# The second layernorm's rows on ScalarE with folded vectors, and the scaling of k's softmax on GpSimd

### Which function is being tuned?

```python
sa, ca, ga, sb, cb, gb = six vectors of 256 for each of the 8 batches
h = layernorm(x) * (1 + ca) + sa
x = x + ga * attention(h)          # linear attention with softmax of q and of k over each head, 16 heads of 32
h = layernorm(x) * (1 + cb) + sb   # the second layernorm
x = x + gb * ffn(h)

# attention: k = softmax(k) ; ... ; out = ln(silu(p) * o @ W_out)
# ffn(h):
weights = h @ router_w + router_b  # one number for a row
# the 127 rows of the largest weights go through rope attention and an MLP, times their weight;
# every other row comes out as it is, so for it x + gb * h
```

### What does the change do?

The softmax scaling of k goes from VectorE to GpSimd, behind the gate's product. The second layernorm's rows are normalized by ScalarE, as x times rstd plus a shift that GpSimd makes; VectorE's two passes go. The vectors are folded once at the start: (1+cb)*gb, sb*gb and (1+cb)*router_w. So VectorE's router product reads the normalized rows, one slot later, and a constant (sb times router_w, plus the bias) is added for each batch. GpSimd's output takes three passes in place of two, one slot later, ahead of the gate's product. The power of the second layernorm and z's low half move behind the update of the state. The load of the expert part's vectors is issued one slot earlier, the load of the tail's vectors is split in two, and the expert part normalizes its gathered rows in the same way.

```diff
+            def x_scale(t):
+
+                pool.wait_ge(var4, t + 1)
+                after(pool, xn_ready, t)
+                step(pool.tensor_tensor(x_shift[:], mv[:, 3, 0:1], minus[:], ALU.mult))
+                link(pool.tensor_tensor(rs[:, 3:4], mv[:, 3, 1:2], nhalf[:], ALU.pow))
+                pool.tensor_tensor(x_shift[:], x_shift[:], rs[:, 3:4], ALU.mult).then_inc(rstd4, 1)
+
+            def put_out(b, i):
+
+                t = b * NT + i
+                if i == 0:
+                    pool.wait_ge(mod_o_loaded, (b + 1) * 16)
+                pool.wait_ge(x1_ready, t + 1)
+                if t >= 2:
+
+                    pool.wait_ge(out_stored[(i - 2) % 4], fourth(b, i - 2) if i >= 2 else fourth(b - 1, i - 2 + NT))
+                step(pool.tensor_tensor(ob[:, i % 2, :], x1[:, i % 4, :], mod_b[:, 4, :], ALU.add))
+                pool.wait_ge(xn_ready, t + 1)
+                link(pool.tensor_tensor(xa[:], xn[:], mod_b[:, 3, :], ALU.mult))
+                pool.tensor_tensor(ob[:, i % 2, :], ob[:, i % 2, :], xa[:], ALU.add).then_inc(ob_ready, 1)
...
+                if t >= 2:
+                    put_out(b if i >= 2 else b - 1, (i - 2) % NT)
...
+                if not (last and i == NT - 1):
+                    k_scale(t + 1, (i + 1) % 2)
...
-                if tail:
-                    power(rs[:, 3:4], mv[:, 3, 1:2], var4, t, rstd4)
...
                 if ahead:
                     z_scale(t + 3)
-                    z_low(t + 3)
...
+                if ahead:
+                    z_low(t + 3)
+                if tail:
+                    x_scale(t - 1)
                 hook(4 * i + 2)
-                if tail:
-                    pool.wait_ge(h2_ready, t)
-                    if i >= 3 or not first:
-
-                        pool.wait_ge(out_stored[(i - 3) % 4], fourth(b, i - 3) if i >= 3 else fourth(b - 1, i - 3 + NT))
-                    link(pool.tensor_tensor(ob[:, (i - 1) % 2, :], h2[:], mod_b[:, 4, :], ALU.mult))
-                    pool.tensor_tensor(ob[:, (i - 1) % 2, :], ob[:, (i - 1) % 2, :], x1[:, (i - 1) % 4, :],
-                                       ALU.add).then_inc(ob_ready, 1)
+
+            def k_scale(t, par):
+
+                pool.wait_ge(k_rec_ready, t + 1)
+                heads = k_e[par].rearrange("p (h d) -> p h d", d=HD)
+                pool.tensor_tensor(heads, heads, k_rec[:, :, None].to_broadcast([P, H, HD]), ALU.mult
+                                   ).then_inc(k_scaled, 1)
...
+            def x_norm(t, n):
+
+                act.wait_ge(rstd4, t + 1)
+                after(act, ob_ready, t)
+                after(act, w_ready, t)
+                act.activation(xn[:], x1[:, n, :], ACT.Identity, bias=x_shift[:, 0:1], scale=rs[:, 3:4]
+                               ).then_inc(xn_ready, 1)
...
                     z_high(t + 3)
+                if not (first and i == 0):
+                    x_norm(t - 1, (i - 1) % 4)
...
-            def softmax_kb():
-                step(dve.reciprocal(k_rec[:], k_sum[:]))
-
-            def softmax_kc(par):
-                dve.tensor_tensor(k_heads[par], k_heads[par], k_rec[:, :, None].to_broadcast([P, H, HD]), ALU.mult
-                                  ).then_inc(k_scaled, 1)
+            def softmax_kb(t):
+                after(dve, k_scaled, t)
+                dve.reciprocal(k_rec[:], k_sum[:]).then_inc(k_rec_ready, 1)
...
-            def tail_f():
+            def tail_f(t):
+                after(dve, rstd4, t)
                 aggregate(3, 2, var4)
 
-            def tail_g(b, i):
-                dve.wait_ge(var4, b * NT + i + 1)
-                step(dve.scalar_tensor_tensor(h2t[:], x1[:, i % 4, :], mv[:, 3, 0:1], mod_b[:, 2, :], ALU.subtract,
-                                              ALU.mult))
-
-            def tail_h(b, i):
-                t = b * NT + i
-                dve.wait_ge(rstd4, t + 1)
-                after(dve, ob_ready, t)
-                dve.scalar_tensor_tensor(h2[:], h2t[:], rs[:, 3:4], mod_b[:, 3, :], ALU.mult, ALU.add
-                                         ).then_inc(h2_ready, 1)
-
-            def tail_i(b, i):
-                dve.wait_ge(h2_ready, b * NT + i + 1)
-                step(dve.tensor_tensor_reduce(wj[:], h2[:], rw_row[:], 1.0, 0.0, ALU.mult, ALU.add, w_all[:, i:i + 1]))
+            def tail_i(t):
+
+                dve.wait_ge(xn_ready, t + 1)
+                dve.tensor_tensor_reduce(wj[:], xn[:], mod_b[:, 2, :], 1.0, 0.0, ALU.mult, ALU.add,
+                                         w_all[:, t % NT:t % NT + 1]).then_inc(w_ready, 1)
...
+                if t >= 2:
+                    tail_i(t - 2)
...
-                    sync()
-                    fl(dve.tensor_scalar(wf[:], w_all[:], rb_col[:, 0:1], None, ALU.add))
+                    dve.wait_ge(mod_f_loaded, (b + 1) * 16)
+                    fl(dve.tensor_tensor_reduce(fj[:], mod_f[:, 2, :], rw_row[:], 1.0, 0.0, ALU.mult, ALU.add,
+                                                w_const[:, 0:1]))
+                    fl(dve.tensor_scalar(w_const[:], w_const[:], rb_col[:, 0:1], None, ALU.add))
+                    dve.wait_ge(w_ready, (b + 1) * NT)
+                    fl(dve.tensor_scalar(wf[:], w_all[:], w_const[:, 0:1], None, ALU.add))
...
-                    dve.wait_ge(mod_f_loaded, (b + 1) * 16)
-                    dve.wait_ge(s["frstd"], b + 1)
-                    fl(dve.scalar_tensor_tensor(fj[kk, :], x1s[kk, :], fmv[kk, 0:1], mod_f[kk, 0, :], ALU.subtract,
-                                                ALU.mult))
-                    fl(dve.scalar_tensor_tensor(hs[kk, :], fj[kk, :], frs[kk, 0:1], mod_f[kk, 1, :], ALU.mult,
-                                                ALU.add))
-                    fl(dve.tensor_tensor_reduce(fj[kk, :], hs[kk, :], rw_row[kk, :], 1.0, 0.0, ALU.mult, ALU.add,
+                    dve.wait_ge(s["fnorm"], b + 1)
+                    fl(dve.tensor_tensor_reduce(fj[kk, :], hn[kk, :], mod_f[kk, 0, :], 1.0, 0.0, ALU.mult, ALU.add,
                                                 ws[kk, 0:1]))
-                    fl(dve.tensor_scalar(ws[kk, 0:1], ws[kk, 0:1], rb_col[kk, 0:1], None, ALU.add))
-
+                    fl(dve.tensor_scalar(ws[kk, 0:1], ws[kk, 0:1], w_const[kk, 0:1], None, ALU.add))
+                    fl(dve.tensor_tensor(hs[kk, :], hn[kk, :], mod_f[kk, 1, :], ALU.mult))
+                    fl(dve.tensor_tensor(hs[kk, :], hs[kk, :], mod_f[kk, 2, :], ALU.add))
```

More of the change, by code:

```diff
@@ L76, in adaln_kernel @@
     FC = F // P
-    NMOD = 7
+    NMOD = 10
     assert HD == QUAD and DC == 2 and G == 4 and E == 512 and NT == 8 and F == 1024
@@ L164, in adaln_kernel @@
         mod_b = sb("mod_b", [P, 5, D])
-        mod_f = sb("mod_f", [P, 3, D])
+        mod_f = sb("mod_f", [P, 4, D])
         xt = sb("xt", [P, NT, D])
@@ L200, in adaln_kernel @@
         x1 = sb("x1", [P, 4, D])
-        h2t = sb("h2t", [P, D])
-        h2 = sb("h2", [P, D])
+        xn = sb("xn", [P, D])
+        xa = sb("xa", [P, D])
+        x_shift = sb("x_shift", [P, 1])
+        w_const = sb("w_const", [P, 1])
+        f_shift = sb("f_shift", [P, 1])
         wj = sb("wj", [P, D])
@@ L265, in adaln_kernel @@
         w_junk2 = g3
-        modr = qkt[:].rearrange("p a g t -> p (a g t)")[:, 0:NMOD * D].rearrange("p (n d) -> p n d", n=NMOD)
+        modr = bigf[:, 0:NMOD * D].rearrange("p (n d) -> p n d", n=NMOD)
         ang, kq = (t[:].rearrange("p (n h) a d -> p n (h a d)", n=2)[:, :, 0:8 * PT] for t in (rA, rB))
@@ L291, in adaln_kernel @@
         mod_a_loaded = sem("mod_a_loaded")
-        mod_b_loaded = sem("mod_b_loaded")
+        mod_b_loaded, mod_o_loaded = sem("mod_b_loaded"), sem("mod_o_loaded")
         mod_f_loaded = sem("mod_f_loaded")
@@ L306, in adaln_kernel @@
         scores_done, probs_a, probs_b = sem("scores_done"), sem("probs_a"), sem("probs_b")
-        v_proj = sem("v_proj")
+        v_proj, k_rec_ready = sem("v_proj"), sem("k_rec_ready")
         kb_psum, k_nat_ready = sem("kb_psum"), sem("k_nat_ready")
@@ L312, in adaln_kernel @@
         var3, rstd3, xb_ready, y_used = sem("var3"), sem("rstd3"), sem("xb_ready"), sem("y_used")
-        x1_ready, rstd4, h2_ready = sem("x1_ready"), sem("rstd4"), sem("h2_ready")
+        x1_ready, rstd4, xn_ready = sem("x1_ready"), sem("rstd4"), sem("xn_ready")
+        w_ready = sem("w_ready")
         var4 = sem("var4")
@@ L319, in adaln_kernel @@
         names = ("wf_ready wbc_psum wbc_ready rank_ready rmin_ready rmin_psum ge_ready pre_psum onehot_ready idx_psum "
-                 "idx_ready x1s_loaded mrow_loaded trig_loaded trig_stored fvar frstd fms frms hn_ready mT_psum mT_ready "
+                 "idx_ready x1s_loaded mrow_loaded trig_loaded trig_stored fvar frstd fnorm fms frms hn_ready mT_psum mT_ready "
                  "msel_psum hnT_psum hnT_ready msel_ready ang_ready trig_ready qkv_psum rope_ready vf_ready "
@@ L395, in load_mod_b, with load_mod_o @@
             def load_mod_b(b):
```

(74 more changed lines are left out.)

### What does the profiler show before the change?

The page is one execution under the profiler, slowest core; times in us unless marked ns, Lnnn a source line. Parts: engine busy times, 40 slices in busy tenths (PEclk is TensorE's granted clock), DMA queues, the critical chain, the costliest instruction groups (busy, mean ns, idle before and its releaser), DMA issues. The chain is left out here.

```text
span 1693.5 us, 43647 instructions
## 1 busy us (share of the span) xinstructions
PE 1356.9 (80%) x17544; PEld 911.3 (54%) x17544; DVE 1304.0 (77%) x3017; ACT 660.8 (39%) x1286; POOL 771.1 (46%) x1138
## 2 busy tenths in 40 slices
PE   3388998788888798788988888798987889797344
PEld 1155555466555565466654665465654655465233
DVE  6589899777988789777997779877897879875421
ACT  2433445243523445243433345234442435333211
POOL 3444554643554344643555354633546345633210
PEclk8599999899988999898988989899988998998656
DMA  6000011100111001100101001100101001100000
GB/s 203 30 8 23 27 36 39 43 24 14 45 19 44 17 21 39 39 27 11 48 16 47 14 20 43 34 26 17 49 15 40 20 23 43 31 17 11 26 16 4
DMA packets 66840, 53.70 MB, mean 32 GB/s; under 512 B 33040, under 2 KB 60336, under 8 KB 66640
## 3 DMA queue, kind: packets, MB, share of 16 engines
q1 hardware_dynamic: 41136, 44.29, 8.3%
q0 software_dynamic: 25504, 6.63, 2.3%
HBM read 32.26 MB, written 18.40 MB: 30 GB/s over the span
## 5 line engine op out<-in xcount | busy, mean ns | idle before, releaser
L541 POOL TENSOR_TENSOR rs<-mv,nhalf 128x1 f32<-128x1 f32 x192 | 110.1, 573 | 321.0 <-DVE mv L1376 320.8
L737 PE MATMUL ps<-Whl,zT 128*128 128x512 f16 x512 | 210.3, 411 | 16.2 <-POOL stage L536 9.2
L739 PE MATMUL ps<-Whl,zT 128*128 128x512 f16 x512 | 208.1, 406 | 0.0
L740 PE MATMUL ps<-Whl,zT 128*128 128x512 f16 x512 | 206.5, 403 | 0.0
L584 POOL TENSOR_TENSOR gate<-gate,rec 128x512 f32<-128x512 f32 x64 | 67.2, 1050 | 251.1 <-DVE rec L1451 250.9
L796 PE MATMUL ps<-Wo_s,ogT 128*128 128x256 f32 x512 | 154.3, 454 | 10.8 <-DVE qk_e L1420 9.1
L1174 ACT ACTIVATE k_nat<-ps 128x512 f32<-128x512 f32 x64 | 38.2, 597 | 272.6 <-PE ps L866 272.6
L796 PEld LDWEIGHTS ps<-Wo_s,ogT 128*128 128x128 f32 x512 | 112.2, 230 | 37.5 <-DVE qk_e L1420 19.0
L1120 ACT ACTIVATE z<-hbuf,z_shift,rs 128x256 f32<-128x256 f32 x64 | 38.4, 600 | 219.5 <-POOL z_shift L549 193.3
L790 PE MATMUL ps<-blocks,qkt 128*128 128x4 f32 x512 | 71.3, 262 | 51.9 <-POOL qkt L578 46.4
L790 PEld LDWEIGHTS ps<-blocks,qkt 128*128 128x128 f32 x512 | 70.9, 209 | 75.2 <-POOL qkt L578 65.3
(11 more groups left out here) (328 smaller groups left out, 3509.5 us busy)
## 6 DMA issues: line engine op xcount, KB each, us to landing
xt<-in_L_attn_x_dram SPq DMA_DIRECT2D x64, 128.0 KB, 3.6
out_dram<-ob SPq DMA_DIRECT2D x64, 128.0 KB, 1.7
x_rows<-x SPq DMA_DIRECT2D x64, 128.0 KB, 2.0
mod_b<-mod_rows SPq DMA_DIRECT2D x8, 640.0 KB, 4.4
mod_f<-mod_rows SPq DMA_DIRECT2D x8, 384.0 KB, 5.0
Wf<-in_L_ffn_w_dram SPq DMA_DIRECT2D x2, 1024.0 KB, 9.3
mod_a<-mod_rows SPq DMA_DIRECT2D x8, 256.0 KB, 3.7
big<-in_L_wmod_dram SPq DMA_DIRECT2D x1, 1536.0 KB
```

Of the source, the lines that this page charges most:

```text
L541: pool.tensor_tensor(dst, src, nhalf[0:dst.shape[0], :], ALU.pow).then_inc(done, 1)
L737: pe.matmul(ps[:, bank, :], zT[:, i % 2, 0, c, :], Whl[:, 0, c, nn], start=(first and c == 0), stop=False)
L739: pe.matmul(ps[:, bank, :], zT[:, i % 2, 0, c, :], Whl[:, 1, c, nn], start=False, stop=False)
L740: mm = pe.matmul(ps[:, bank, :], zT[:, i % 2, 1, c, :], Whl[:, 0, c, nn], start=False, stop=(not first and c == DC - 1))
```

### How fast was the old version?

| | |
|---|---|
| median of 3 runs | 1699.09 us (1693.70 to 1706.06) |
| profiled execution | 1695.18 us, span 1693.5 us, mean granted clock 0.889 |
| TensorE busy | 1356.9 us, 80% |
| VectorE busy | 1304.0 us, 77% |
| GpSimd busy | 771.1 us, 46% |
| ScalarE busy | 660.8 us, 39% |
| GpSimd, gate product, 128x512 by a broadcast of 128x16 (line 584) | 1050 ns each, x64 |
| ScalarE, scale and shift of 128x256 (line 1120) | 600 ns each, x64 |
| one slot, from gate product to gate product at 799.55 and 818.86 us | 19.3 us |

### Did it help?

Run time went down by 1.3%.

The kernel after takes 1671.84 us (median of 16 runs, 1663.2 to 1684.4), the kernel before in the same rounds 1694.62 us. The ratio is 0.9865 (95% interval 0.9841 to 0.9889): 1.35% or 22.8 us faster. I had forecast 62 us, and the time lies inside the range I gave (1595 to 1683). The profiled execution took 1664.73 us, against 1695.18 for the one before, so the traces differ by 30.5 us where the medians differ by 22.8.

A forecast was written before the change was run, and what follows sets the result against it. TensorE and VectorE were taken as nearly level, with TensorE's own work limiting after the change. About 1.0 us a slot, 64 us, less 2 us for the last expert part gave 1699 - 62 = 1637 us, range 1595 to 1683.

The forecast's parts named there:

- The term of 2 us: At the end of the kernel: the last expert part's longer chain and new wait for its vectors cost 2 us.
- The wait for the expert vectors: In the last expert part: a new wait for its vectors, counted within the 2 us taken off the gain.
- About 1.0 us a slot, since TensorE then limits: In the slots: of VectorE's 2.03 us saved, about 1.0 us a slot shortens the time, 64 us in all.
- VectorE reaches the tail's statistics and the gated output 1.1 to 1.6 us sooner: On a plain slot's path: VectorE, relieved of 2.03 us a slot, starts both 1.1 to 1.6 us sooner.
- z comes about 2 us sooner: On GpSimd: z's shift goes ahead of the second layernorm's power, so z can come about 2 us sooner.
- GpSimd can carry the scaling of k: GpSimd, busy 46%, takes the scaling at 1.05 us, within 2.2 us a slot of added work, 140 us in all.
- The three output passes push back the gate's product by 0.7 us: On GpSimd ahead of the gate: the three output passes can delay the gate's product by about 0.7 us.
- ScalarE's new pass ahead of the copy of q, the way to a slower kernel: On ScalarE: waiting for GpSimd's chain holds q's copy 1.5 us beyond VectorE's relief, some 1740 us; slower by over 1%: 0.05.

### Why the prediction had the direction right and the size wrong

**The main cause.** The kernel became 22.8 us faster because VectorE lost three passes a slot and GpSimd makes z's shift sooner, which shortened the way to TensorE's inputs in the slots where TensorE had time to wait: in slots 0, 1 and 2 VectorE's gated output, which TensorE projects, began 2.2, 1.7 and 0.5 us sooner. (A batch has the slots 0 to 7. A slot is timed from the start of GpSimd's gate product, the multiplication of the gate by the reciprocal denominators, to the start of the next.) What each of the two gave was not tested apart. The gain stayed at a third of the forecast mainly because the same change put the normalization of the expert part's gathered rows on ScalarE, in order behind the copies of q, k and v. With that one pass on VectorE instead (0.42 us) the kernel took 1649.11 us in place of 1671.84, a ratio of 0.9702 to the kernel before in place of 0.9865. So this placement ate 22.7 us by the medians (28 by the ratios), as much as the whole measured gain.

**How it ate them.** VectorE waited 2.3 us in each batch until ScalarE, whose copy of v waits for TensorE, came to the expert rows. TensorE was then idle for 3.50 us ahead of the matmuls of the denominators instead of 1.74, and the granted clock fell from 1.00 to 0.55 and 0.59 in the 4 us that followed (a mean between the levels of 2.4 and 1.2 GHz), so that the output's eight matmuls took 2.85 us instead of 1.89. With the shorter wait of 1.74 us the clock stayed at 1.00. About half of the loss is the wait (1.74 us in the interval from slot 3), and half is the clock behind it (1.68 us in the next). The Trainium skill, "PSUM — Partial Sum Buffer", section "Engine vs sequencer instructions", says that ScalarE's, VectorE's and GpSimd's queues are strict FIFO. The trace agrees: the expert rows' shift was ready at 692.77 and the pass began at 694.40, behind a copy that needed nothing of it. The Trainium skill, "TensorE: Matmul & The Clock Gate", section "HAM oscillation — how this bites in real kernels", tells of matmuls that start cold, at the lower clock, after TensorE has waited for data; the rows at 1.00 and 0.55 show it here.

**The step that failed.** The forecast was 64 us gained in the slots less 2 us for the longer chain of the last expert part and the new wait for its vectors. The term of 2 us was mis-sized. It held the chain of the last batch only and put that of the other seven at nothing. The chain itself added 0.9 us at the end (aggregate to mean square 3.42 us before, 4.28 after), where nothing stands ahead of it on ScalarE, but 3.4 us in each batch where it shares ScalarE's order with the slot. So the chain and the wait cost about 31 us in place of 2: 24 us in seven batches and 6.8 at the end. In the traces the slots gave 40.0 us of the forecast 64 as it was, and 57.1 us with that pass on VectorE. The traces differ by 30.5 us and the medians by 22.8; the cause of these other 8 us stays open.

**The wait for the expert vectors.** This was part of the same 2 us. The new constant is the first thing the last expert part needs, and its load is issued behind the last output store: VectorE waited 5.89 us. With the load issued ahead of the last two stores this wait was gone, the kernel took 1664.07 us (ratio 0.9774), and the span from the last gate product to the end fell from 136.8 to 130.7 us. The first gate product also starts 2.3 us later than before (93.17 against 90.86), which I had not counted.

**About 1.0 us a slot, since TensorE then limits.** This was right for most slots, 0.75 us in the mean of all eight: the intervals from slots 0, 1, 2 and 4 fell by 2.2, 1.2, 1.1 and 1.2 us, those from slots 5 and 6 by 1.2 and 0.6. That TensorE limits in slots 7 and 0 is shown: with a further VectorE pass of 0.43 us left out, both intervals stayed at 19.45 and 16.21 us with TensorE busy for 19.02 and 15.76 us of them, and the whole kernel moved by 4 us where 27 us of work were gone (1667.79 us). With the same pass out, the interval from slot 5 fell to 26.2 us, so VectorE counts there. The slot of 19.3 us that the prediction reasons from is a slot 7, the one kind that gained nothing (19.5 to 19.4 us); the mean before is 24.0 us.

**VectorE reaches the tail's statistics and the gated output 1.1 to 1.6 us sooner.** This failed in that slot 7: the statistics began 5.65 us behind the gate's product before and 5.77 after, the gated output 7.45 us both times. Two passes of the expert part stand there beside GpSimd's scaling of k and took 1.26 and 0.83 us in place of 0.41 and 0.42, so the 1.1 us saved was lost again. In slots 0 to 2 and 4 to 6 the gated output began 0.5 to 2.2 us sooner, in slot 3 it began 0.5 us later.

**z comes about 2 us sooner.** This was right in size: 1.3 us in that slot, 0.8 us (slot 4) to 3.6 us (slot 0) in the others.

**GpSimd can carry the scaling of k.** This was right on balance, but it is not clear of noise as a gain by itself. The move alone, on the kernel before, gave 1691.74 us (ratio 0.9983, 0.9965 to 1.0001): one microsecond less in two slots, one more in slot 3, where GpSimd's two gathers start behind it. The pass took 1.20 us in place of the 1.05 forecast. Without the move but with the rest of the change the kernel took 1684.78 us (0.9923). In that kernel the interval from slot 3 is 24.2 us, with the move 25.3, so the scaling costs 1.1 us there. The parts alone give 3 and 13 us, the whole 23; why they add to more I did not test apart.

**The three output passes push back the gate's product by 0.7 us.** This is not seen: in 57 of 64 slots GpSimd still sat idle until VectorE's reciprocal ahead of the gate's product, 150.0 us in all. In the other seven a gather stands directly ahead of it, as before.

**ScalarE's new pass ahead of the copy of q, the way to a slower kernel.** The mechanism is there, but its price was less than I gave it. ScalarE waited 126.9 us in its 64 passes for GpSimd's shift, and in 46 of 64 slots the copy of q began right behind the pass. TensorE waited for the copy of v for 15.7 us in 7 intervals from slot 1 (before, 0.7 us in each of two); no run took this wait away, and the interval from slot 1 is 1.2 us shorter than before in spite of it. The larger price came one place further on, at the expert rows. With both placements mended I estimate 1671.8 - 22.7 - 6.1 = 1643 us from the measured differences, near the 1637 forecast; the two were not run together, so that nearness is not shown. The price of the slower case does not follow from its own words either: 1.5 us a slot more than VectorE's relief gives is 96 us over 64 slots, some 1795 us, and the 0.6 in its sum has no source.

### What carries over to other kernels?

A pass that moves to a less busy engine is priced by what stands ahead of it there, not by its own length: look up in that engine's order what it waits for before your pass. When a change adds a term that a later stage needs first, follow its load in the DMA queue as well, above all at the end, where nothing hides it. And a wait that starves TensorE is paid twice when the clock falls behind it.

### What was not expected of the hardware?

The clock gives slots two lengths. In the kernel after, the interval from slot 5 in six batches running is 28.30, 26.67, 28.32, 26.68, 28.30 and 26.68 us. Busy times of two neighbours:

```profile
728.23:756.55 28.32, 24.54 (x317) 17.87 (x316) 18.95 (x40) 14.72 (x34) 12.25 (x21) 0.94 0.05 15
915.54:942.22 26.68, 22.92 (x317) 17.12 (x316) 18.94 (x40) 14.71 (x34) 12.25 (x21) 1.00 0.05 17
```

Idle time is the same (3.78 and 3.76 us); 317 instructions take TensorE 1.62 us longer at a mean clock of 0.94. The pattern differs between traces of kernels with the same slots: with only the last load moved, the interval from slot 4 took 25.57 us in four of seven batches, which is 24.05 us in all seven here. So a change of under 10 us is better read in the intervals than in the total.

VectorE and GpSimd slow each other. The scaling of k on VectorE took 691 to 4183 ns before, median 1100, for the same 128x512: 1.10 us where a pass of GpSimd of 128x256 ran beside it, 0.69 us where GpSimd only issued a gather. On GpSimd it takes 1036 to 1491, and the expert part's product of two tiles, which now runs beside it on VectorE, went from a median of 412 ns to 1266:

```profile
L1802 DVE TENSOR_TENSOR fj<-y x8: 360/1266/1267, 414.4 to 1637.0; 127x256 f32<-127x256 f32 x8
```

With the scaling put back on VectorE the median is 412 ns again, with the scaling alone moved it is 1264.

The Trainium skill, "SBUF — State Buffer", section "Who interferes with whom", says that a VectorE instruction with two inputs in SBUF contends with a GpSimd instruction that reads SBUF. The numbers agree with it. So some 0.4 us of the 1.05 us that VectorE lost with the scaling had been waiting for GpSimd already; this is an estimate from 1100 and 691 ns.
